# One transformer block on one core: a new order of copies, ranks and matmul groups, and scatter-adds that skip pad rows

## The chip, the core and the metric

The kernel runs on one core of a Trainium2 chip. Its engines each take their instructions in order: TensorE (PE, with PEld for its weight loads), VectorE (DVE), ScalarE (ACT), GpSimd (POOL) and SyncE (SP), which issues most of the DMAs. The metric is the device time of one execution in microseconds (us). Before the change the median of three runs is 501.59 us (500.37 to 501.96).

## What is computed

```python
x = x + tanh(g_xattn) * attention(layernorm(x), ctx)      # x: 4 x 512 x 512
x = x + tanh(g_ffn) * moe(layernorm(x))

def attention(p, c):
    kv = c @ W_k.T + b_k
    sim = (p @ kv) @ kv.T * 512 ** -0.5
    sim = (sim - mean(sim)) * rsqrt(var(sim) + 1e-6) * gamma + beta
    return softmax(sim)

def moe(x):                                                # 2048 tokens of 512
    scores = softmax(x @ gate_weight.T)                    # 8 experts
    w, i = top_k(scores, 2);  w = w / sum(w)
    y = sum over the two experts of w * (silu(x @ g.T) * (x @ u.T)) @ d.T     # hidden width 352
    return y + (silu(x @ sg.T) * (x @ su.T)) @ sd.T        # shared expert, hidden width 704
```

All is float32. The kernel does the products of the experts with each operand split into two float16 parts, high and low, and three products for each pair (`PRODUCTS`).

## The kernel before

**Two parts.** The first part works through the 2048 tokens in eight pairs of 128-row tiles (`NPAIR = 8`). It computes attention, the router and the shared expert, and splits the weights of the eight experts, which arrive in 64 eighths (`load_eighth` on SP, `split_eighth` for the high half on ScalarE, `weight_low` for the low half on VectorE, L843). Four staging buffers hold the eighths, so that each load waits for the `weight_low` four eighths earlier. Each token row is written to its two slots in DRAM (`scatter`, L491). The second part, the slot loop, works through 39 slot tiles of 128 rows sorted by expert (`SLOT_TILES`): SP fetches a tile in four pieces (`regroup`), VectorE transposes it, TensorE multiplies gate, up and down, and GpSimd adds the rows to the output in DRAM with an indirect DMA (L546). With these inputs 36 of the 39 tiles hold tokens and three are spare. A slot without a token is a pad row, whose index points to one of 128 rows behind the real output. A table made by `slot_order` on VectorE (`add_after`) says how many earlier scatter-adds each one has to wait for.

**One step of the first part.** `step(m)` stands once for each engine, and each engine goes through its own copy in the written order; semaphores join them. In step m the shared expert of pair m is computed in three thirds (gate into `g_ps` or `xt_ps`, up into `u_ps`, both L1335), beside the attention of pairs m+1 and m+2. The second product of pair m-1 (`pair_down`, L1376 and L1394, 17 matmuls for each of two tiles) is done in step m too. TensorE's order is: gate 0, up 0, both downs of pair m-1, router logits, gate 1, up 1, token transposes, gate 2, token transposes, similarities, up 2, ranks (`router_ranks`, L1324 and L1325).

The hidden values of a third go through all the other engines: ScalarE's tanh (`third_tanh`, L673), VectorE's products (`third_gate`, L851 to L859, and `third_hidden`, L868 or L871), ScalarE's high half (`third_high`, L683 to L687), and the low half on GpSimd (`third_low_half`, L455 and L460). One half of the last chunk has its low half on VectorE (`half_low_half`, L878), which VectorE does in the step after, behind `attention_add` and `third_gate(m, 0)`. `pair_down` waits for it:

```python
for j in range(FULL - 1):          # 4 chunks, 12 matmuls
    chunk(j, j == 0)
pe.wait_ge(hidden_low, THIRDS * m + 3)
pe.wait_ge(half_low, m + 1)
chunk(FULL - 1, False)             # 3 matmuls, and 2 behind them
```

`third_up` waits for the `third_hidden` of the third before (`hidden_ready`), since both use `u_ps`.

**ScalarE's step** has `norm` (L606, L615), which waits for VectorE's L969, and behind it, in step 0, the last key copy (`prep_xkv(3)`) and the squares of the similarities (`square_sims`, L585). VectorE's L918 waits for the squares, GpSimd's root (L472) for L918, and VectorE's L931 for the root. The step ends with `exp_router`, `third_high(m, 2)` and one `split_eighth`.

**The junction.** Ahead of the slot loop TensorE waits for the last `weight_low`. SP loads the last eighth, stores one output tile, and loads the last rows of x1 once that store has landed; the regrouping of the second slot tile stands behind that.

Of the kernel before, what the change touches and what calls it, by code (L numbers as in the profile page):

```python
# [7 lines left out]
E, F, TOPK = 8, 352, 2  # L8
FS = 2 * F
P = 128  # L10
T = B * I
# [38 lines left out]
def flamingo_block(nc, x, xT, ctxT, wkT, bk, gates, gamma, beta, gwT, ssrc, wsrc, out):  # L50
# [16 lines left out]
    with ctx:  # L67
# [205 lines left out]
        def _(sp):  # L273
# [125 lines left out]
            regroup(0, 0)  # L399
            load_eighth(i + 6)  # L400
            load_eighth(i + 7)
            store_out(NPAIR - 2, 1)
            load_eighth(i + 8)
            load_x1(NPAIR - 1, 1)
            regroup(1, 1)
            load_meta(0, 0)
# [20 lines left out]
        def _(pool):  # L427
# [96 lines left out]
            def slot_step(s, r):  # L524

                if not (isinstance(s, int) and s == SLOT_TILES):
                    hidden_low_half(SHARED_UNITS + s, r)
                if not (isinstance(s, int) and s == 0):
                    if isinstance(s, int) and s == 2:
                        pool.wait_ge(order_ready, 1)  # L530
                    if not (isinstance(s, int) and s < 3):
                        earlier = [pool.value_load(add_after[0:1, p, ds(s - 1, 1)], min_val=16, max_val=16 * TABLE)
                                   for p in range(2)]
                    pool.wait_ge(rows_ready, NTILE + s)
                    if isinstance(s, int) and s == 1:

                        pool.wait_ge(out_stored[0], 16 * NPAIR)
                        pool.wait_ge(out_stored[1], 16 * NPAIR)
                    elif isinstance(s, int) and s == 2:
                        pool.wait_ge(rows_added[0], 16)  # L540
                    else:
                        for p in range(2):
                            pool.sem_inc(pool_held, 1)
                            pool.wait_ge(rows_added[p], earlier[p])
                    pool.sem_inc(pool_held, 1)
                    pool.indirect_dma_start(  # L546
                        out=out, out_offset=bass.IndirectOffsetOnAxis(meta[:, 1 - r, 0:1].bitcast(i32), 0),
                        in_=rows[:, 1 - r, :], in_offset=None, compute_op=ALU.add).then_inc(rows_added[1 - r], 16)

            slot_steps(pool, slot_step)  # L550

# [1 line left out]
        def _(act):  # L553
# [145 lines left out]
            def step(m):  # L699
                n, i, c = m + 1, STEP_FIRST[m], STEP_CHUNKS[m]  # L700
                split_eighth(i)
                if m:
                    third_tanh(m, 0)
                for u in range(1, c - 4):
                    split_eighth(i + u)
                norm(n)
                if m == 0:
                    prep_xkv(3)
                if n + 1 < NPAIR:
                    square_sims(n + 1)  # L710
                third_high(m, 0)
                split_eighth(i + max(c - 4, 1))
                third_tanh(m, 1)
                for u in range(max(c - 3, 2), c - 1):
                    split_eighth(i + u)
                tokens_out(n, 0)
                third_high(m, 1)
                third_tanh(m, 2)
                tokens_out(n, 1)
                if n + 1 < NPAIR:  # L720
                    exp_sims(n + 1)
                exp_router(m)
                third_high(m, 2)
                split_eighth(i + c - 1)

            act.wait_ge(constants_made, 10)
            act.activation(table[:, :], half_m[:, :], ACT.Tanh)
# [62 lines left out]
        def _(dve):  # L790
# [275 lines left out]
            def slot_order():  # L1066
# [3 lines left out]
                settle()  # L1070
                tick(dve.tensor_reduce(tab[:, 3, :], past_tiles, AX.X, ALU.add))
                settle()
                tick(dve.tensor_tensor(iota_s[:, :], iota_s[:, :], tab[:, 3, :], ALU.subtract))
                settle()
                tick(dve.scalar_tensor_tensor(iota_s[:, :], tab[:, 0, :], float(E), iota_s[:, :], ALU.is_ge, ALU.mult))
                settle()
                for p in range(2):
                    tick(dve.scalar_tensor_tensor(add_after[:, p, :], iota_s[:, :], float(1 - p), tab[:, 3, :],
                                                  ALU.add, ALU.add))
                settle()  # L1080
                tick(dve.tensor_scalar(add_after[:, :, :], add_after[:, :, :], 1, None, ALU.arith_shift_right))
                settle()
# [113 lines left out]
            third_hidden(m, 2)  # L1196
            weight_low(i + 7)
            half_low_half(m)
            shared_out(m - 1, 1)
            weight_low(i + 8)  # L1200
            weight_low(i + 9)
            dve.wait_ge(tables_ready, 1)
            slot_tokens_out(0, 0)
# [39 lines left out]
        def _(pe):  # L1243
# [153 lines left out]

            def step(m):
                third_gate(m, 0)
                third_up(m, 0)  # L1400
                if m:
                    pair_down(m - 1, 0)
                    pair_down(m - 1, 1)
                else:
                    prep_keys(3)
                    sims(2)
# [8 lines left out]
                if m + 3 < NPAIR:  # L1415
                    sims(m + 3)
                third_up(m, 2)
                router_ranks(m)

            def warm(count):  # L1420

# [67 lines left out]
            pair_down(m, 0)  # L1489
            pair_down(m, 1)  # L1490
            pe.wait_ge(tables_ready, 1)
            pe.wait_ge(eighth_low, EXPERT_CHUNKS)

            def slot_step(s, r):
                U = SHARED_UNITS + s
                last, first = isinstance(s, int) and s == SLOT_TILES, isinstance(s, int) and s == 0
                if not last:
                    w = expert(s)
                    pe.wait_ge(tokens_left, s + 1)
                    pe.wait_ge(hidden_ready, U)  # L1500
                    up_or_gate(g_ps, GATE, slots_t[:, r, :, :, :], w).then_inc(gate_ready, 1)
                    up_or_gate(u_ps, UP, slots_t[:, r, :, :, :], w, range(UP_FIRST))
# [75 lines left out]
```

## Time and profile before

| | |
|---|---|
| median of three runs | 501.59 us (500.37 to 501.96) |
| the profiled execution's own time | 500.54 us |
| its span, first to last instruction | 498.6 us |
| mean granted TensorE clock | 0.985 of 2.4 GHz |
| TensorE matmuls busy | 462.7 us (93%) |
| VectorE busy | 348.9 us (70%) |
| ScalarE, GpSimd busy | 182.3 us (37%), 184.1 us (37%) |

The span is one execution, taken by the hardware profiler; the remaining 1.9 us of its own time lie around it. Step 0 runs from about 43 us, a later step starts every 27.3 us, and the slot loop starts at 254 us. In the timelines a row gives start and length in us, engine, line, operation, the tiles written and read, the count, and in brackets the idle time of the engine before it with what ended that.

### The profile page before, as it was taken

The numbers are of one execution on the slowest core, as the hardware profiler recorded it, in microseconds if no ns is written. First come the engines' busy times: TensorE is split into PE (matmuls) and PEld (weight loads), VectorE is DVE, ScalarE is ACT, GpSimd is POOL, SyncE is SP. The second block draws the span as 40 slices with busy tenths as digits, with TensorE's granted clock in tenths as the row PEclk, the third lists the DMA queues.
The fourth block names the chain that finished last, engine by engine and source line by source line (L and its number), as shares of the span: only waits on it lengthen the run. The fifth ranks groups of instructions, "written<-read, shape, count | busy, mean of one in ns | idle before, by whom it ended". The sixth has DMA issues, their size and how long they took to land.

```text
span 498.6 us, 11953 instructions
## 1 busy us (share of the span) xinstructions
PE 462.7 (93%) x3364; PEld 303.4 (61%) x3365; DVE 348.9 (70%) x786; ACT 182.3 (37%) x370; POOL 184.1 (37%) x184
## 2 busy tenths in 40 slices
PE   6989789898989898999979999999999999999991
PEld 5556548575766666696636566556666666566650
DVE  2579799898989899898965556665565666555540
ACT  2686646475665564654421111111111111111110
POOL 2011317161533425265302334433433444344342
PEclk9999999999999999999989999999999999999996
DMA  7992247585858665578754544455564455555533
GB/s 242 414 407 89 88 151 239 167 274 178 268 167 277 206 212 175 176 226 280 223 144 68 86 85 86 85 90 97 88 107 87 85 86 88 92 98 98 95 44 43
DMA packets 59134, 77.43 MB, mean 155 GB/s; under 512 B 12000, under 2 KB 32096, under 8 KB 58592
## 3 DMA queue, kind: packets, MB, share of 16 engines
q1 hardware_dynamic: 50928, 58.17, 38.1%
q0 software_dynamic: 8176, 18.88, 20.1%
q8 instruction: 17, 0.28, 0.2%
q14 instruction: 13, 0.11, 0.1%
HBM read 47.06 MB, written 29.96 MB: 154 GB/s over the span
## 4 chain that ended last, share of the span: by engine, by line
PE 56%; DVE 27%; issue 5%; ACT 4%; POOL 4%; DMA 2%; POOLq 0%; DVEq 0%; ACTq 0%
PE d_ps L1471 15%; PE g_ps L1454 14%; PE u_ps L1454 14%; DVE wr L843 5%; PE d_ps L1376 3%; PE sim_ps L1462 3%; POOL slots_d L491 2%; DVE wr L952 2%; DVE mask L993 2%; PE g_ps L1335 2%; PE u_ps L1335 2%; DVE stats_x L959 2%; DVE wr L938 2%; DVE wr L931 2%; DVE stats_x L907 1%
## 5 line engine op out<-in xcount | busy, mean ns | idle before, releaser
L546 POOL DMA_INDIRECT out<-rows,meta x39 | 60.7, 1558 | 70.1 <-DMA out<-rows,meta 37.4
L1454 PE MATMUL u_ps<-wr,slots_t 128*128 x468 | 83.5, 316 | 0.0
L1471 PE MATMUL d_ps<-wr,stage 128*128 x351 | 82.1, 380 | 0.3 <-DVE stage L894 0.3
L1454 PE MATMUL g_ps<-wr,slots_t 128*128 x468 | 76.9, 315 | 3.0 <-issue 2.0
L1235 DVE TENSOR_SCALAR rows<-d_ps,meta,ffn_gate 128x512 f32<-128x512 f32 x39 | 31.6, 810 | 53.9 <-PE d_ps L1471 37.0
L1454 PEld LDWEIGHTS g_ps<-wr,slots_t 128*128 128x128 f16 x468 | 45.5, 98 | 33.5 <-issue 8.6
L1335 PE MATMUL u_ps<-ring,ws 128*128 128x256 f16 x480 | 56.4, 273 | 7.5 <-DVE act_h L871 7.4
L466 POOL TENSOR_TENSOR stage<-act_h,stage 128x352 f16<-128x352 f32 x39 | 32.9, 843 | 81.8 <-ACT stage L697 81.8
L697 ACT ACTIVATE stage<-act_h 128x352 f16<-128x352 f32 x39 | 19.4, 496 | 114.5 <-DVE act_h L888 114.5
L1454 PEld LDWEIGHTS u_ps<-wr,slots_t 128*128 128x128 f16 x468 | 44.7, 99 | 21.0
L1335 PEld LDWEIGHTS u_ps<-ring,ws 128*128 128x128 f16 x480 | 46.3, 98 | 17.1 <-DVE act_h L871 8.8
L1471 PEld LDWEIGHTS d_ps<-wr,stage 128*128 128x128 f16 x351 | 34.3, 98 | 36.5 <-issue 0.4
L1376 PE MATMUL d_ps<-ws,hid_t 128*128 128x512 f16 x240 | 54.7, 379 | 0.3 <-POOL hid_t L460 0.3
L843 DVE SCALAR_TENSOR_TENSOR wr<-stage,wr 128x544 f16<-128x544 f32 x64 | 47.3, 755 | 9.9 <-ACT wr L661 9.7
L894 DVE COPY stage<-sim_ps 128x768 f16<-128x768 f16 x39 | 21.7, 558 | 39.8 <-PE sim_ps L1462 35.5
L1173 DVE STREAM_TRANSPOSE slots_t<-ring 128x1024 f16<-128x1024 f16 x39 | 48.2, 1235 | 1.1 <-DMA ring<-slots_d 1.1
L695 ACT ACTIVATE act_h<-g_ps 128x352 f32<-128x352 f32 x39 | 18.1, 463 | 78.9 <-PE g_ps L1454 78.9
L661 ACT ACTIVATE wr<-stage 128x544 f16<-128x544 f32 x64 | 39.3, 647 | 12.9 <-DMA stage<-wsrc 12.9
L491 POOL DMA_INDIRECT slots_d<-wr,slot_of x32 | 34.0, 1061 | 20.6 <-DVE wr L1026 14.2
L1376 PEld LDWEIGHTS d_ps<-ws,hid_t 128*128 128x128 f16 x240 | 23.2, 98 | 27.1 <-POOL hid_t L460 0.8
L1335 PE MATMUL g_ps<-ring,ws 128*128 128x256 f16 x288 | 35.1, 281 | 0.2 <-ACT ring L624 0.2
L1335 PE MATMUL xt_ps<-ring,ws 128*128 128x256 f16 x288 | 33.4, 273 | 0.0
(196 smaller groups left out, 611.8 us busy)
## 6 DMA issues: line engine op xcount, KB each, us to landing
stage<-wsrc SPq DMA_DIRECT2D x64, 272.0 KB, 3.4
ring<-slots_d SPq DMA_DIRECT2D x156, 64.0 KB, 2.9
wr<-ssrc SPq DMA_DIRECT2D x4, 1088.0 KB, 18.1
wr<-xT SPq DMA_DIRECT2D x4, 1024.0 KB, 12.7
wr<-x SPq DMA_DIRECT2D x8, 512.0 KB, 5.7
x_d<-wr SPq DMA_DIRECT2D x16, 256.0 KB, 4.5
rows<-x_d SPq DMA_DIRECT2D x16, 256.0 KB, 4.3
out<-rows SPq DMA_DIRECT2D x16, 256.0 KB, 3.3
```

The source lines that it names most:

```text
L466: pool.tensor_tensor(act_hl[:, p, 1, 0:F], act_h[:, p, 0:F], act_hl[:, p, 0, 0:F], ALU.subtract)\
L491: pool.indirect_dma_start(out=slots_d, out_offset=bass.IndirectOffsetOnAxis(slot_of[:, m, c, t:t + 1], 0), in_=slot_rows(m, fp32)[:, t, :] ...
L546: pool.indirect_dma_start(out=out, out_offset=bass.IndirectOffsetOnAxis(meta[:, 1 - r, 0:1].bitcast(i32), 0), in_=rows[:, 1 - r, :], in_of ...
L661: act.activation(wr[:, e, 0, u * CHUNK:(u + 1) * CHUNK], stage[:, i % STAGES, :], ACT.Copy, scale=WSCALE)\
L843: dve.scalar_tensor_tensor(w[:, 1, :], stage[:, i % STAGES, :], WSCALE, w[:, 0, :], ALU.mult, ALU.subtract).then_inc(eighth_low, 1)
L894: dve.tensor_copy(act_t[:, p, :, :, :], ht_v).then_inc(hidden_left, 1)
L1173: dve.transpose(slots_t[:, r, :, :, :].rearrange("p s c (b j) -> p b (s c) j", b=Q), grouped[:, r, :].rearrange("p (b k j) -> p b k j", b= ...
L1235: dve.tensor_scalar(rows[:, 1 - r, :], d_ps[:, 1 - r, :], w, ffn_gate[:, 0:1], ALU.mult, ALU.mult)\
L1335: mm = pe.matmul(ps, ws[:, b, at + c * stride:at + c * stride + P], ring[:, m % 2, :, a, c, :], start=(c == 0 and i == 0), stop=(c == HC - ...
L1376: mm = pe.matmul(d_ps[:, t, :], hid_t[:, a * FULL + j, cols], ws[:, b, SDOWN + j * H:SDOWN + (j + 1) * H], start=(first and i == 0), stop= ...
L1454: mm = pe.matmul(ps[:, 0:F], xs[:, a, c, :], w[:, b, at + c * F:at + (c + 1) * F], start=(c == 0 and i == 0), stop=(c == HC - 1 and i == 2))
L1471: mm = pe.matmul(d_ps[:, p, :], act_t[:, p, a, c, :], w[:, b, DOWN + c * H:DOWN + (c + 1) * H], start=(c == 0 and i == 0), stop=(c == FC - ...
```

## The change

- **SP:** the load of the last eighth stands ahead of one output store instead of behind it.
- **GpSimd:** the scatter-add gets a bound on its row index, so that pad rows are left out; in `slot_order` two instructions that made the spare tiles wait for one another are gone.
- **ScalarE:** in step 0 the last key copy and the squares come before `norm`; at the end of every step the last `split_eighth` comes before `third_high(m, 2)`.
- **VectorE:** in the last step one `weight_low` comes before an output add.
- **TensorE:** the ranks of pair m-1 move from the end of step m-1 behind the first gate of step m, and the first down of pair m-1 from behind the first up to ahead of it. The last step keeps its order. The wait for the last weights moves behind the register load that picks the first tile's expert.

```diff
             load_eighth(i + 7)
+            load_eighth(i + 8)
             store_out(NPAIR - 2, 1)
-            load_eighth(i + 8)
...
-                        in_=rows[:, 1 - r, :], in_offset=None, compute_op=ALU.add).then_inc(rows_added[1 - r], 16)
+                        in_=rows[:, 1 - r, :], in_offset=None, bounds_check=T - 1, oob_is_err=False,
+                        compute_op=ALU.add).then_inc(rows_added[1 - r], 16)
...
-                norm(n)
                 if m == 0:
                     prep_xkv(3)
-                if n + 1 < NPAIR:
+                    square_sims(n + 1)
+                norm(n)
+                if 0 < m < NPAIR - 2:
                     square_sims(n + 1)
...
                 exp_router(m)
+                split_eighth(i + c - 1)
                 third_high(m, 2)
-                split_eighth(i + c - 1)
...
-                tick(dve.tensor_tensor(iota_s[:, :], iota_s[:, :], tab[:, 3, :], ALU.subtract))
-                settle()
-                tick(dve.scalar_tensor_tensor(iota_s[:, :], tab[:, 0, :], float(E), iota_s[:, :], ALU.is_ge, ALU.mult))
-                settle()
                 for p in range(2):
-                    tick(dve.scalar_tensor_tensor(add_after[:, p, :], iota_s[:, :], float(1 - p), tab[:, 3, :],
-                                                  ALU.add, ALU.add))
+                    tick(dve.tensor_scalar(add_after[:, p, :], tab[:, 3, :], float(1 - p), None, ALU.add))
...
             half_low_half(m)
+            weight_low(i + 8)
             shared_out(m - 1, 1)
-            weight_low(i + 8)
...
                 third_gate(m, 0)
+                if m:
+                    router_ranks(m - 1)
+                if m:
+                    pair_down(m - 1, 0)
                 third_up(m, 0)
                 if m:
-                    pair_down(m - 1, 0)
                     pair_down(m - 1, 1)
...
                 third_up(m, 2)
-                router_ranks(m)
+                if m == NPAIR - 2:
+                    router_ranks(m)
...
             pe.wait_ge(tables_ready, 1)
-            pe.wait_ge(eighth_low, EXPERT_CHUNKS)
...
                     w = expert(s)
+                    if first:
+                        pe.wait_ge(eighth_low, EXPERT_CHUNKS)
                     pe.wait_ge(tokens_left, s + 1)
```

## Rows read from the trace of the kernel before

**Rows 1.** The page: the chain that ended last, by engine.
```profile
PE 56%; DVE 27%; issue 5%; ACT 4%; POOL 4%; DMA 2%; POOLq 0%; DVEq 0%; ACTq 0%
```

**Rows 2.** Windows: length, busy time and instructions of each engine, clock, DMA.
```profile
111.60:138.90 27.30, 25.48 (x213) 18.35 (x212) 24.66 (x69) 15.87 (x35) 11.36 (x11) 1.00 0.70 230
...
193.50:212.00 18.50, 16.51 (x123) 10.72 (x122) 16.50 (x42) 10.43 (x24) 4.84 (x5) 0.91 0.52 165
```

**Rows 3.** Timeline of TensorE in the third step.
```profile
118.79 2.80 PE L1335 MATMUL u_ps<-ring,ws 128*128 128x256 f16 x24 [1.36 <-DVE act_h L871]
121.42 3.40 PE L1376 MATMUL d_ps<-ws,hid_t 128*128 128x512 f16 x15
```

**Rows 4.** Timeline of VectorE in the third step.
```profile
120.07 0.75 DVE L843 SCALAR_TENSOR_TENSOR wr<-stage,wr 128x544 f16<-128x544 f32 x1 [1.33 <-ACT wr L661]
...
123.23 0.42 DVE L878 TENSOR_TENSOR hid_t<-act_h,hid_t 64x256 f16<-64x256 f32 x1
...
126.08 0.69 DVE L868 SCALAR_TENSOR_TENSOR act_h<-act_h,u_ps 128x512 f32<-128x512 f32 x1
127.00 0.16 DVE L969 SCALAR_TENSOR_TENSOR x_shift<-moments_x,x_r 128x2 f32<-128x2 f32 x1 [0.23 <-POOL x_r L477]
```

**Rows 5.** Timelines of ScalarE and GpSimd at the start of the third step.
```profile
118.76 0.42 ACT L686 ACTIVATE hid_t<-act_h 64x256 f16<-64x256 f32 x1
...
119.39 1.19 ACT L661 ACTIVATE wr<-stage 128x544 f16<-128x544 f32 x2
...
119.56 0.67 POOL L460 TENSOR_TENSOR hid_t<-act_h,hid_t 128x256 f16<-128x256 f32 x1 [5.82 <-ACT hid_t L687]
```

**Rows 6.** Timeline of TensorE: three idle times and the matmuls behind them.
```profile
64.86 2.79 PE L1335 MATMUL u_ps<-ring,ws 128*128 128x256 f16 x24 [1.94 <-DVE act_h L871]
...
196.45 0.18 PE L1324 MATMUL misc<-both,slots_t 128*128 128x16 f16 x1 [1.99 <-DVE before L1000]
...
196.56 4.45 PE L1335 MATMUL g_ps<-ring,ws 128*128 128x256 f16 x24
...
253.97 2.60 PE L1454 MATMUL g_ps<-wr,slots_t 128*128 x12 [2.03 <-issue]
```

**Rows 7.** Timelines of step 0: ScalarE, VectorE, GpSimd.
```profile
47.22 0.81 ACT L606 ACTIVATE wr<-wr,x_shift,x_r 128x512 f32<-128x512 f32 x1 [3.11 <-DVE x_shift L969]
...
52.03 0.16 DVE L918 SCALAR_TENSOR_TENSOR sims_q<-sims_squares,x_term 128x2 f32<-128x2 f32 x1 [1.96 <-ACT slots_t L585]
53.02 1.63 DVE L843 SCALAR_TENSOR_TENSOR wr<-stage,wr 128x544 f16<-128x544 f32 x1 [0.83 <-ACT wr L661]
...
55.18 1.40 DVE L931 SCALAR_TENSOR_TENSOR wr<-sim_ps,sims_r,wr 128x512 f32<-128x512 f32 x2
...
52.92 1.16 POOL L455 TENSOR_TENSOR hid_t<-act_h,hid_t 128x512 f16<-128x512 f32 x1
```

**Rows 8.** Timelines of step 6: TensorE and VectorE.
```profile
200.84 2.78 PE L1335 MATMUL u_ps<-ring,ws 128*128 128x256 f16 x24
...
205.15 0.42 DVE L878 TENSOR_TENSOR hid_t<-act_h,hid_t 64x256 f16<-64x256 f32 x1
```

**Rows 9.** The junction: chain (start, length), and VectorE's timeline.
```profile
247.87 3.45 DMA stage<-wsrc
...
252.77 1.21 issue
...
255.25 1.25 DVE L1173 STREAM_TRANSPOSE slots_t<-ring 128x1024 f16<-128x1024 f16 x1 [1.12 <-DMA ring<-slots_d]
```

**Rows 10.** The end: chain, and the timeline of VectorE and GpSimd.
```profile
483.94 0.82 DVE rows L1235
...
485.74 4.41 DMA out<-rows,meta
...
487.95 0.81 DVE L1235 TENSOR_SCALAR rows<-d_ps,meta,ffn_gate 128x512 f32<-128x512 f32 x1 [2.73 <-PE d_ps L1471]
490.95 1.55 POOL L546 DMA_INDIRECT out<-rows,meta  x1 [3.65 <-DMA out<-rows,meta]
```

## The prediction

> **What bounds the kernel now.** I read the chain that ended last first [rows 1]: no one engine sets the time. From 254 us on, the slot loop is TensorE back to back, and no edit touches that loop's matmuls. So what the change is worth is decided in the eight steps before it, at the junction between steps and slots, and in the last tiles. Next the windows [rows 2]: a steady step lasts 27.30 us and holds 25.48 of TensorE and 24.66 of VectorE work, so both engines are nearly full and only waits can tell which one leads. The timelines of the third step tell it. TensorE waits 1.36 us ahead of the first up group, for VectorE's L871 [rows 3]; the rest of its 1.82 us of idle time (27.30 - 25.48) is the wait ahead of the rank matmuls. VectorE's own waits are 1.33 us for ScalarE's last weight split and 0.23 us for GpSimd's root [rows 4]; otherwise its queue runs through, so its written order sets the period, and TensorE has the slack.
>
> **TensorE's new order, with ScalarE's swap (steps 1 to 6).** Ranks and the first down now stand ahead of the first up. The old wait is filled with work, but the down has a wait of its own: after 12 of its 17 matmuls (15 take 3.40 us [rows 3], so 12 end some 2.6 us after the start) it needs `half_low`, which VectorE gives only with L878, ended at 123.65 [rows 4]. Before, the down reached that point at 121.42 + 2.6 = 124.0, just behind it. Now it gets there about 3 us sooner, and what stands queued behind the waiting matmul is the up group; VectorE's L868 waits for that.
>
> The swap on ScalarE helps: the last split no longer stands behind `third_high` (two pieces from 118.76 on) but starts as soon as the router's exponentials end, some 0.2 us ahead of those: near 118.58 for 119.39, 0.81 us earlier [rows 5]. VectorE's 1.33 us wait shrinks to about 0.5, and L878 ends at 122.84. From there: 0.06 to start, 1.1 for the five matmuls left, 2.78 for the up group, which gives 126.8 for L868. By its own queue VectorE would be there at 126.08 - 0.81 = 125.27, so it now waits 1.53 us. In that time GpSimd's root arrives, so L969 follows 0.62 us after L868's start instead of 0.92: 0.3 back. Sum per step: -0.81 + 1.53 - 0.3 = +0.42, and L969 leads on to norm, the token transposes and the rest, so everything moves with it. Steps 2 to 5: **+1.7 us**. Step 1 has no wait of VectorE for a split to win back: 1.53 - 0.3 = **+1.2**. In step 6, L878 ended at 205.57 and the up group started at 200.84 [rows 8]; now L878 comes 0.81 earlier, at 204.76, and the up 1.16 behind it, at 205.9, with one down (3.7 us) already done: 205.9 - 200.84 - 3.7 = **+1.4**, and TensorE works without a stop from there into step 7, so all of it counts. Bounds: 0 per step if L878 is early enough; 1.2 if the swap wins nothing.
>
> A rule speaks against the swap. GpSimd's L460 (0.67 us at 119.56 [rows 5]) moves about 0.4 us later, to where VectorE now does its next instructions. A VectorE instruction met by GpSimd arithmetic is slow in this trace: one L843 took 1.63 us beside GpSimd's L455 [rows 7], 0.75 at 120.07 [rows 4]. The Trainium skill (GPSIMD Engine Reference, Specifications) says that GpSimd shares its SBUF interfaces with VectorE and contends with instructions that have two SBUF inputs, and L952, two such, stands there. By it some 0.2 us per step go back, 1 us in all.
>
> **TensorE's clock.** The new idle time comes in one piece. A step of 27.72 us with 25.48 of work leaves 2.2 us, up to 2.6 when the tails that the busy figure counts twice are taken off; in step 6 it is longer, as step 5 has no similarity matmuls to fill the time. In this trace, after idle times of 1.99 and 2.03 us TensorE ran at its lower level of 1.2 GHz: after the first of them 24 matmuls took 4.45 instead of 2.78 us, and the granted clock of that stretch is 0.91; after 1.94 us it did not [rows 2, 6]. The price is 4.45 - 2.78 = 1.67 us, and it falls on the remaining down matmuls and the up group, for which VectorE already waits. I charge step 6, the longest idle, and two of steps 3 to 5: **+5.0 us**. Step 2's idle is shorter (its predecessor's period is), and in step 1 the slow matmuls would run where the down still waits. Bounds: 0, and all six steps, 10.0.
>
> **Step 0.** ScalarE idles 3.11 us ahead of the norm at 47.22 and does the last key copy and the two squares after it; VectorE's L918 waits 1.96 us for those [rows 7]. Done in the idle time, they free 1.9 us of ScalarE behind the norm: the next split, and so L843 at 53.02, comes at 51.2, and ends at 51.9 if it no longer meets GpSimd's L455. With one L851 (0.7) behind it L931 starts at 52.5 rather than 55.18. GpSimd's root, done by 52.9 after L918 at 52.03, comes earlier with L918. **-2.7 us**; bounds 1.9 (the ScalarE time alone) and 2.8.
>
> **The junction.** The last `weight_low` that a load waits for moves ahead of one 0.75 us output add, so the last eighth load (247.87, and 3.45 to land) is issued 0.6 us sooner; TensorE's register load no longer follows its wait for the weights, which was most of the 1.21 us between the wait's end (252.77) and 253.97 [rows 6, 9]. The first tile could start 1.6 us earlier, at full clock. But the output store now stands behind that load and its add is 0.7 us later; the next row load waits for that store, and the second tile's regrouping stands behind it, for which VectorE waited 1.12 us already [rows 9]. I take **-0.7**; bounds 0 and -1.6.
>
> **Scatter-adds.** Inside the loop they are covered by TensorE's period; a longer instruction for the check would be, too. With these inputs 36 of 39 tiles hold tokens, so the last three scatter-adds move nothing and wait for no other of the three. The last one started at 490.95, released by the landing of the one before; its rows were ready at 488.76. The one before it started 0.98 us after its rows (484.76, 485.74) [rows 10], so now 489.74: -1.2. Landing took 4.41 us, of which 1.55 is GpSimd's own instruction; a scatter without rows saves between 0 and 2.86, and I take the middle, 1.5. Together **-2.7**; bounds -4.1, and +0.4 if the check doubled the instruction. By the Trainium skill (DMA: Bandwidth & Descriptors, Anatomy of one DMA — SWDGE (gpsimd) path) a DMA costs about 2 us fixed plus bytes over 436 GB/s, so an estimate for 256 KB less is 0.6 and not 1.5: then the sum would be 0.9 worse. The two instructions less in `slot_order` (0.2 us each) stand in VectorE's idle time of the first tile: nothing.
>
> **Sum.** -2.7 + 1.2 + 1.7 + 1.4 + 5.0 - 0.7 - 2.7 = +3.2 us on the profiled execution's 500.54, 503.7. That execution lies 1.05 under the median of the runs, so I forecast 501.59 + 3.2 = 504.8, slower by 0.6%. About 0.3%, 1.5 us, is what a measurement of this kernel can tell from no change.
>
> **Rivals.**
> 1. The clock stays at 2.4 GHz through the new idle times. For it: 1.94 us did nothing. Against it: 1.99 and 2.03 did. Then +3.2 - 5.0 = -1.8, 499.8: faster by 0.36%, on the other side. It decides from about one slow step: 1.8 us of clock loss is zero change. Chance 0.20, half of it within 0.3%.
> 2. The end gives only its 1.2, or nothing, as skipped rows cost as much as moved ones: +4.7 to +5.9, about 507. For it: half of the landing time is not seen as data. Chance 0.12.
> 3. The clock falls in all six steps: +8.2, 509.8. Against it: step 2's idle is under 1.94. Chance 0.10.
> 4. The down doesn't wait, as L878 comes some 3 us sooner than I place it. Then the steps win 0.81 each: -2.7 - 5 x 0.81 - 0.7 - 2.7 = -10, 491. Against it: L878 stands behind L952, which needs the last exponentials. Chance 0.08.
>
> My forecast keeps 0.50; its own range is 502 to 508, so a fifth of that, and half of rival 1, lie within 0.3%. Faster is the other half of rival 1 and rival 4, 0.18; same 0.20; slower the rest, 0.62. The range from 499.5 to 509.0 leaves out rival 4 and most of rival 3.
>
> **What would show it.** In steps 2 to 6: five down matmuls after an idle time of 2 us or more that ends with L878, a wait of VectorE's L868 for the up group, no 1.33 us wait ahead of the last L843, a step of 27.7 us at full clock and 29.4 otherwise, PEclk under 1.0 there. L931 of step 0 near 52.5. The last scatter-add 1 us after its rows. I am wrong if L868 does not wait, if the clock row stays at 1.00, or if the instruction itself grows past GpSimd's idle time.

## The result and the profile after

The changed kernel takes 514.43 us (513.60 to 516.13) where the kernel before takes 501.77: a ratio of 1.0246, 95% interval 1.0200 to 1.0293. It is slower by 12.7 us; forecast were 3.2, and the range ended at 509.0. The profiled execution took 514.64 us with a span of 512.8, 14.2 longer than the span before. 1.2 of these lie ahead of every edit (step 0's `x_shift` starts at 48.23 us instead of 47.03; runs 5, 8, 9 and 13 to 17, which change nothing ahead of it, have 47.7 to 49.5), so 13.0 are to be explained. All comparisons are of fast executions; the one profile that fell in a slow one, experiment 11's, is not read. Line numbers moved by one to three: L880 is the `half_low` subtraction (L878 before), L870 `third_hidden` (L868), L971 `x_shift` (L969), L1373 and L1391 the downs, L1332 gate and up.

First the windows of steps 1, 3, 5 and of the stretch from the wait in step 6 on (length, busy time of TensorE, its weight loads, VectorE, ScalarE, GpSimd, then clock, DMA share, GB/s).

```profile
57.00:84.30 27.30, 23.25 (x181) 15.85 (x180) 23.17 (x60) 13.64 (x30) 9.51 (x10) 0.87 0.41 130
...
111.60:138.90 27.30, 24.43 (x190) 16.83 (x189) 23.11 (x66) 15.14 (x33) 9.14 (x10) 0.94 0.64 206
...
166.20:193.50 27.30, 24.43 (x207) 17.70 (x206) 24.23 (x63) 15.13 (x33) 11.36 (x11) 1.00 0.61 198
212.00:238.00 26.00, 25.27 (x236) 19.58 (x237) 20.53 (x70) 12.06 (x24) 11.07 (x11) 0.91 0.57 186
```

Where [rows 2] had 1.00 in the third step, there is 0.94: TensorE ran part of it at 1.2 GHz. VectorE, 24.66 us busy there before, has 23.11, so the written order of VectorE no longer sets the period; it waits. The timelines of TensorE, VectorE and GpSimd in that step say for what.

```profile
121.10 0.73 DVE L845 SCALAR_TENSOR_TENSOR wr<-stage,wr 128x544 f16<-128x544 f32 x1 [0.51 <-ACT wr L662]
121.75 0.67 POOL L460 TENSOR_TENSOR hid_t<-act_h,hid_t 128x256 f16<-128x256 f32 x1 [6.15 <-ACT hid_t L688]
121.93 0.52 DVE L951 TENSOR_SCALAR coef<-rsum,gates_t 128x2 f32<-128x2 f32 x1
...
124.53 0.42 DVE L880 TENSOR_TENSOR hid_t<-act_h,hid_t 64x256 f16<-64x256 f32 x1
...
125.09 1.44 PE L1373 MATMUL d_ps<-ws,hid_t 128*128 128x512 f16 x3 [2.87 <-DVE hid_t L880]
126.33 1.06 PE L1391 MATMUL d_ps<-ws,hid_t 128*128 128x512 f16 x2
127.18 3.15 PE L1332 MATMUL u_ps<-ring,ws 128*128 128x256 f16 x24
...
130.43 0.69 DVE L870 SCALAR_TENSOR_TENSOR act_h<-act_h,u_ps 128x512 f32<-128x512 f32 x1 [2.96 <-PE u_ps L1332]
131.04 0.15 DVE L971 SCALAR_TENSOR_TENSOR x_shift<-moments_x,x_r 128x2 f32<-128x2 f32 x1
```

Read it as the prediction's chain: the split's wait is down to 0.51 us (1.33 in [rows 4]); the down stands 2.87 us for L880; its last five matmuls run at half speed (1.06 for the two that take 0.59 at full clock); the up group follows; L870 waits 2.96 us for it, and L971 comes 0.61 behind L870 instead of 0.92. Next the same place in steps 1, 5 and 6.

```profile
64.67 5.96 PE L1373 MATMUL d_ps<-ws,hid_t 128*128 128x512 f16 x15 [4.05 <-issue]
...
184.30 0.81 PE L1373 MATMUL d_ps<-ws,hid_t 128*128 128x512 f16 x3 [2.87 <-DVE hid_t L880]
...
212.41 1.44 PE L1373 MATMUL d_ps<-ws,hid_t 128*128 128x512 f16 x3 [4.63 <-DVE hid_t L880]
...
214.49 3.85 PE L1332 MATMUL u_ps<-ring,ws 128*128 128x256 f16 x24
```

Step 1 waits 4.05 us and then takes 5.96 us for 15 matmuls, against 3.40 in [rows 3]. The profile names no releaser there; in the program the down waits there for its weights' low half, and the last piece of that on VectorE (L838) ends at 64.57, 0.10 us ahead of it. Step 5 idles as long as step 3 and keeps its clock. Then the junction, VectorE, SP and TensorE.

```profile
258.99 0.74 DVE L902 SCALAR_TENSOR_TENSOR rows<-d_ps,ffn_gate,rows 128x512 f32<-128x512 f32 x1
...
259.75 0.34 SPq L321 DMA_DIRECT2D out<-rows  x1
263.49 0.33 SPq L316 DMA_DIRECT2D rows<-x_d  x1
264.60 1.88 SPq L372 DMA_DIRECT2D ring<-slots_d  x4
...
264.40 1.96 PE L1455 MATMUL g_ps<-wr,slots_t 128*128 x12 [0.70 <-DVE wr L845]
...
268.93 1.25 DVE L1170 STREAM_TRANSPOSE slots_t<-ring 128x1024 f16<-128x1024 f16 x1 [1.94 <-DMA ring<-slots_d]
...
271.48 3.52 PE L1455 MATMUL g_ps<-wr,slots_t 128*128 x12 [3.32 <-DVE act_h L890]
```

The first tile's gate starts 0.70 us behind its last weights and at full clock, as planned ([rows 6]: 2.03 idle, 2.60 us). But the second tile's tokens are late, their transpose holds up the products behind it on VectorE, TensorE idles 3.32 us, and the second gate runs at 1.2 GHz. In the loop and at its end, TensorE's gates (one per tile), then VectorE's last row and GpSimd's last scatter-add:

```profile
392.05 1.95 PE L1455 MATMUL g_ps<-wr,slots_t 128*128 x12
397.90 1.96 PE L1455 MATMUL g_ps<-wr,slots_t 128*128 x12
404.26 2.00 PE L1455 MATMUL g_ps<-wr,slots_t 128*128 x12 [0.34 <-issue]
...
503.30 0.81 DVE L1232 TENSOR_SCALAR rows<-d_ps,meta,ffn_gate 128x512 f32<-128x512 f32 x1 [2.73 <-PE d_ps L1472]
505.17 1.55 POOL L546 DMA_INDIRECT out<-rows,meta  x1 [2.46 <-issue]
```

A tile takes 5.85 us, or 6.36 where TensorE waits ahead of a gate for nothing that the profile shows. The last scatter-add starts 1.06 us after its rows (2.19 in [rows 10]), yet from its start to the end of the span it is 7.63 us, against 498.6 - 490.95 = 7.65 before.

The table cuts both spans at the same instructions (`x_shift` of each step, the last L880, the first and last row of the slot loop). The clock's part is the difference to the kernel with filler below, whose steps hold 2.4 GHz.

| part | predicted | measured |
|---|---|---|
| step 0 | -2.7 | -2.7 |
| step 1, wait | +1.2 | +1.1 |
| steps 2 to 5, wait and swap | +1.7 | +3.1 |
| step 6, wait | +1.4 | +0.8 |
| clock, steps 1 to 6 | +5.0 | +6.6 |
| step 7 | 0 | +1.4 |
| junction | -0.7 | +1.2 |
| slot loop | 0 | +2.6 |
| end | -2.7 | -1.15 |
| sum | +3.2 | +13.0 |

### The profile page after: what moved, and what is told of

Same layout as the page of the kernel before. It is cut to its first block, busy times and chain, and to the rows that moved or that the text cites. A ratio compares the mean times of both kernels' runs of the same rounds, so it can differ in the third digit from the quotient of the medians.

```text
span 512.8 us, 11989 instructions
## 1 busy us (share of the span) xinstructions
PE 470.1 (92%) x3364; PEld 305.6 (60%) x3365; DVE 350.5 (68%) x784; ACT 182.7 (36%) x370; POOL 184.7 (36%) x184
## 4 chain that ended last, share of the span: by engine, by line
PE 62%; DVE 22%; ACT 5%; issue 4%; POOL 3%; DMA 1%; SPq 0%; POOLq 0%; DVEq 0%; ACTq 0%
PE d_ps L1472 15%; PE g_ps L1455 14%; PE u_ps L1455 13%; PE u_ps L1332 6%; PE d_ps L1373 5%; DVE wr L845 3%; PE sim_ps L1463 2%; DVE wr L954 2%; DVE mask L995 2%; POOL slots_d L491 2%; ACT wr L593 2%; DVE wr L940 2%; PE g_ps L1332 2%; DVE act_h L870 2%; DVE wr L933 1%
## 5 line engine op out<-in xcount | busy, mean ns | idle before, releaser
L1455 PE MATMUL g_ps<-wr,slots_t 128*128 x468 | 78.2, 317 | 5.3 <-DVE act_h L890 3.3
L1455 PE MATMUL u_ps<-wr,slots_t 128*128 x468 | 82.4, 313 | 0.0
L1373 PE MATMUL d_ps<-ws,hid_t 128*128 128x512 f16 x240 | 59.2, 398 | 19.6 <-DVE hid_t L880 15.2
L1332 PE MATMUL u_ps<-ring,ws 128*128 128x256 f16 x480 | 59.1, 281 | 0.3 <-DVE act_h L873 0.3
L1332 PEld LDWEIGHTS u_ps<-ring,ws 128*128 128x128 f16 x480 | 48.3, 101 | 12.1 <-issue 4.5
L1373 PEld LDWEIGHTS d_ps<-ws,hid_t 128*128 128x128 f16 x240 | 23.1, 100 | 48.6 <-issue 26.0
L845 DVE SCALAR_TENSOR_TENSOR wr<-stage,wr 128x544 f16<-128x544 f32 x64 | 45.7, 730 | 4.4 <-ACT wr L662 4.2
L1332 PE MATMUL g_ps<-ring,ws 128*128 128x256 f16 x288 | 33.4, 273 | 0.2 <-ACT ring L625 0.2
L1332 PE MATMUL xt_ps<-ring,ws 128*128 128x256 f16 x288 | 33.4, 273 | 0.0
```

Source lines behind the costliest of these rows:

```text
L845: dve.scalar_tensor_tensor(w[:, 1, :], stage[:, i % STAGES, :], WSCALE, w[:, 0, :], ALU.mult, ALU.subtract).then_inc(eighth_low, 1)
L1332: mm = pe.matmul(ps, ws[:, b, at + c * stride:at + c * stride + P], ring[:, m % 2, :, a, c, :], start=(c == 0 and i == 0), stop=(c == HC - ...
L1373: mm = pe.matmul(d_ps[:, t, :], hid_t[:, a * FULL + j, cols], ws[:, b, SDOWN + j * H:SDOWN + (j + 1) * H], start=(first and i == 0), stop= ...
L1455: mm = pe.matmul(ps[:, 0:F], xs[:, a, c, :], w[:, b, at + c * F:at + (c + 1) * F], start=(c == 0 and i == 0), stop=(c == HC - 1 and i == 2))
```

## The experiments

Each kernel is compared with the kernel before in the same sitting. My theory was the table: separate losses, of which the moved down is the largest. The rival was one common cause, a clock that falls somewhere in any case.

**1. TensorE's order alone.** The kernel before with the diff's hunk on ranks and downs, nothing else.

```diff
+                if m:
+                    router_ranks(m - 1)
+                    pair_down(m - 1, 0)
                 third_up(m, 0)
-                    pair_down(m - 1, 0)
...
-                router_ranks(m)
+                if m == NPAIR - 2:
+                    router_ranks(m)
```

> The kernel before with TensorE's new step order alone (ranks and the first down ahead of the first up). Theory (the down waits for half_low, the up group and VectorE's L868 wait behind it, and the long idle drops the clock): all of the loss and more, since the gains of the other edits (step 0, the split swap, the end) are missing: 513 to 519 us, an idle time of 2 us or more ahead of L878's release in steps 2 to 6. Rival (the loss sits in the other edits, above all GpSimd and VectorE meeting after the swap): within 2 us of before, 500 to 504.

519.68 us, ratio 1.0347 (1.0303 to 1.0390): more than the whole change. Its third step, TensorE:

```profile
130.58 1.10 PE L1376 MATMUL d_ps<-ws,hid_t 128*128 128x512 f16 x3 [3.41 <-DVE hid_t L878]
...
132.32 3.79 PE L1335 MATMUL u_ps<-ring,ws 128*128 128x256 f16 x24
```

Without the swap the wait is longer, 3.41 us, and a step lasts 30.3.

**2. All but the moved down.** The changed kernel with `pair_down(m - 1, 0)` back behind `third_up(m, 0)`.

> The changed kernel with only the first down put back behind the first up group; ranks stay moved, all other edits stay. Theory: faster than before, 495 to 499 us (step 0 -2.7, the swap some -0.8 in each of five steps, the end -1.2, the junction 0 to +2). Rival (swap, junction or scatter-adds at fault): 505 us or more.

501.95 us, 1.0005 (0.9984 to 1.0027). So the moved down costs 12.5 us here, but the other edits don't give the 4 to 6 us expected. They do up to step 6: its steps last 26.72 us, and its last `x_shift` stands at 203.92, 5.0 us ahead of before. Of this 5.4 are lost in step 7 and the junction (first slot row 0.4 behind before), and 2.7 more in the slot loop.

**3. Filler in the down's wait.** The changed kernel with matmuls whose result the down overwrites, ahead of the first down.

```diff
+                if t == 0 and 0 < m < NPAIR - 2:
+                    for _ in range((0, 8, 12, 12, 12, 20)[m]):
+                        pe.matmul(d_ps[:, 0, :], id16[:, :], ws[:, 0, 0:512], start=True, stop=True)
...
```

In step 1, 18 such matmuls stand ahead of the down's wait for its weights.

> The changed kernel with matmuls added whose results are overwritten (18, 8, 12, 12, 12, 20 of 512 columns at the start of the first down of steps 1 to 6), so that TensorE works where it now idles; nothing of the computation changes. Theory: the order costs by its wait and, on top, by the clock; the clock's part in the changed kernel's trace is 1.5 us in each of steps 1, 3, 4 and 2.2 in step 6, some 6.5 us, so 506 to 510 us, and no matmul of the steps at half speed. Rival 1 (the clock is only a symptom, VectorE's queue sets the time anyway): 513 to 516. Rival 2 (the clock is all of it): 500 to 503.

508.46 us, 1.0140 (1.0114 to 1.0165): 6 us of the loss are clock. TensorE and VectorE in its third step, then the window:

```profile
123.95 0.81 PE L1373 MATMUL d_ps<-ws,hid_t 128*128 128x512 f16 x3 [0.26 <-DVE hid_t L880]
...
125.02 2.78 PE L1332 MATMUL u_ps<-ring,ws 128*128 128x256 f16 x24
...
127.91 0.69 DVE L870 SCALAR_TENSOR_TENSOR act_h<-act_h,u_ps 128x512 f32<-128x512 f32 x1 [1.59 <-PE u_ps L1332]
```

```profile
111.60:138.90 27.30, 27.04 (x219) 18.90 (x217) 24.12 (x67) 15.96 (x33) 10.64 (x11) 1.00 0.67 225
```

The matmuls run at full clock, L870 still waits 1.59 us, and a step lasts 28.08, against 26.72 in run 2: this is the price of the wait alone.

**4. The low half early.** The changed kernel with `half_low_half(m - 1)` ahead of `attention_add(n)` on VectorE.

> The changed kernel with VectorE's half_low_half moved ahead of attention_add, so that the down's wait ends some 2.5 us sooner; TensorE's new order stays. Theory: no idle time over 1 us in the steps, no clock drop, no wait of L868 for the up group: 493 to 499 us, at or under the variant with the down put back. Rival (the order itself costs, whatever releases the down, as the up group comes 3.7 us later): 505 us or more.

505.20 us, 1.0054 (1.0026 to 1.0083). In steps 2 to 5 L870 no longer waits and a step lasts 26.9 us, though TensorE still waits for L880, 1.5 to 1.7 us in steps 3 to 5; in steps 1 and 6 L870 keeps a wait of 1.69 and 0.67 us. 9 us are won, but 2.7 stay, and the time lies where the rival put it. It is not in the steps (from step 0's `x_shift` to step 6's this run is 3.0 us shorter than before): experiments 5 to 9 take the other edits one by one, and 10 decides on the rival.

**5 to 8. Single edits on the kernel before.** 5, scatter-adds with both edits (bounds check and shorter waits):

```diff
-                        ... in_offset=None, compute_op=ALU.add)
+                        ... in_offset=None, bounds_check=T - 1, oob_is_err=False, compute_op=ALU.add)
...
-                    tick(dve.scalar_tensor_tensor(add_after[:, p, :], iota_s[:, :], float(1 - p), tab[:, 3, :],
+                    tick(dve.tensor_scalar(add_after[:, p, :], tab[:, 3, :], float(1 - p), None, ALU.add))
```

> Before with the scatter edits alone (pad rows skipped; each scatter waits by the real tiles only). Theory: these edits are what lengthens the loop over the tiles. Between the eighth tile's scaled rows and the last tile's, the changed kernel and the one without the moved down each lost 2.5 to 2.8 us against before, the kernel with only the PE order lost 0.7. Then the last rows come some 2.5 us later than before, the last scatter starts 1.06 us after its rows instead of 2.19, and the time is about 1.4 us over the kernel before: 502 to 503.5. Rival: the loop's small gaps come from the edits ahead of the loop (the reordered copies or the state in which the loop is entered). Then the last rows keep their place and only the 1.1 us at the end shows: 499.5 to 500.5.

502.68 us, 1.0044 (1.0023 to 1.0066).

6, step 0 alone:

```diff
                 if m == 0:
                     prep_xkv(3)
+                    square_sims(n + 1)
+                norm(n)
```

> Before with the reordered step 0 on ScalarE alone. Theory: the 2.7 us that step 0 wins (the x_term and sims chain comes 2.7 us earlier there, in the changed kernel) is carried through all steps, since every later step keeps its period of 27.3 us: x_shift of every later step some 2.7 us earlier and 498 to 499.5 us. Rival: it is given back where the step loop ends, as in the kernel without the moved down, where 5.0 us of lead at the last step's x_shift was 1.6 at the gate behind it; then 500 to 501.5.

499.65 us, 0.9970 (0.9947 to 0.9993): 1.5 us, where the trace has the 2.7 us of step 0 (23.60 instead of 26.32 from its `x_shift` to step 1's).

7, the swap alone:

```diff
+                split_eighth(i + c - 1)
                 third_high(m, 2)
-                split_eighth(i + c - 1)
```

> Before with the swap of the eighth's split and the third high half on ScalarE alone. Theory: the period of a step falls from 27.3 to 26.7 us (the kernel without the moved down showed 26.73; its swap is the one edit inside these steps besides the ranks), and four to five such steps give 2.3 to 2.9 us at the last step's x_shift; what follows depends on where the clock falls in the step before the last: 498 to 500.5. Rival: without the ranks moved, PE's rank matmuls wait in the old place and hold the period at 27.3: 501 to 502.

499.33 us, 0.9968 (0.9951 to 0.9985); its steps last 26.72 us, so the ranks have no part in that.

8, the junction's three edits:

```diff
+            load_eighth(i + 8)
             store_out(NPAIR - 2, 1)
-            load_eighth(i + 8)
...
+            weight_low(i + 8)
             shared_out(m - 1, 1)
-            weight_low(i + 8)
...
-            pe.wait_ge(eighth_low, EXPERT_CHUNKS)
                     w = expert(s)
+                    if first:
+                        pe.wait_ge(eighth_low, EXPERT_CHUNKS)
```

> Before with the edits around the end of the shared part alone (the last eighth's load ahead of the output store on SP, its low half ahead of the output add on DVE, PE's wait for all eighths moved behind the expert's register read). Theory: the first tile's gate starts 0.7 us earlier and at full clock, but the store lands later behind the moved load, so the second tile's tokens arrive later, DVE's transpose of them waits 2 to 2.5 us and blocks the act_h product behind it, the second gate starts 1 us later than before or more, and the slow clock moves into the second tile: rows of the first tile 0.5 to 1.5 us later, 501.5 to 503. Rival (the prediction): the junction gives 0.7 us: 500 to 501.

504.40 us, 1.0062 (1.0044 to 1.0081). More than the theory's 503; the rival, which was the prediction's own term, falls.

**9 and 15. What lengthens the loop.** 9 has the bounds check with the old waits; 15 has it so wide that nothing is skipped (`bounds_check=T + P - 1`).

> Before with the bounds check on the scatters alone: pad rows are skipped, but each scatter keeps the waits of before. With both scatter edits the pieces of PE idle at the start of the loop's odd tiles (period of a tile 5.86 us, up to 6.44) came to 2.8 us instead of 0.5, and the last scatter started 1.1 us sooner. Theory: skipping the pad rows lengthens the loop, whatever the waits: last rows some 2 us later than before and no gain at the end, 502.5 to 504. Rival: the shorter waits do it (scatters set closer), then the loop keeps its length: 500.5 to 502.

502.83 us, 1.0041 (1.0017 to 1.0065).

> Before with the bounds check on the scatters set so wide that no row is left out. Theory (the form): the bounded scatter itself lengthens the start of the loop's odd tiles, so the loop keeps the excess of 2.8 us over a period of 5.86 us, while the last scatter waits for the landing as before: 502.5 to 504. Rival (the skipped rows): with the pad rows written the loop is as before, excess 0.5 to 1.5 us, 501 to 502.

501.92 us, 1.0007 (0.9982 to 1.0032), where the rival put it: it is the skipped rows and not the form. The intervals of runs 9 and 15 overlap, so this rests on the traces as well. I add up by how much the last 36 periods of a tile, from gate to gate, exceed 5.86 us. With rows skipped this gives 2.8 to 5.0 us (the changed kernel 3.1, runs 2 to 5 and 9: 3.2, 4.5, 5.0, 2.8, 2.8), with all rows written 0.5 to 1.8 (before 0.5, run 15 0.8, the eleven others whose profile is read). Most of it stands at the odd tiles, where TensorE's loop jumps back. TensorE in run 9:

```profile
361.05 1.95 PE L1455 MATMUL g_ps<-wr,slots_t 128*128 x12
367.42 1.95 PE L1455 MATMUL g_ps<-wr,slots_t 128*128 x12 [0.35 <-issue]
```

Run 9 also starts its last scatter-add early, at 492.33, 1.05 us after its rows, though it has the old waits: a scatter without rows lands sooner. The scatter-adds from 470 us on, run 9, from issue to landing (an estimate of the trace for each; minimum, median, maximum):

```profile
DMA to landing us min/median/max: 2.7/2.7/4.9
```

In the kernel before the same row reads:

```profile
DMA to landing us min/median/max: 4.4/4.5/5.0
```

**10. The steps' edits with the low half early,** without scatter and junction edits: step 0, swap, ranks, moved down, and the early low half of run 4.

> The changed kernel without its scatter edits and without the edits around the end of the shared part, and with the low half that the first down needs moved ahead of the attention sum on DVE: what is left are step 0, the swap, the ranks and the first down ahead of the up group. Theory (the parts add): 505.2 us with those edits, less 3.1 for the junction and 2.2 for the scatters, so 499.5 to 501.5. Rival: the parts share one loss (clock drops that move from one place to the next), and it stays at 503 to 505.

500.18 us, 0.9968 (0.9942 to 0.9993): the parts add within their intervals, and run 4's missing microseconds were the scatter's and the junction's.

**11 and 12. The edits that pay.** 11 is step 0 and the swap. 12 adds nine matmuls ahead of the slot loop, whose result the first gate overwrites:

```diff
+            for _ in range(9):
+                pe.matmul(g_ps[:, :], id16[:, :], ws[:, 0, 0:512], start=True, stop=True)
             pe.wait_ge(tables_ready, 1)
```

> Before with the reordered step 0 and the swap, the two edits that were faster alone (0.997 and 0.9968 of before). Theory: the leads add ahead of the junction (2.7 and 2.3 to 2.9 us at the last step's x_shift less the different starts), the first slot tile stays slow: 498 to 499 us. Rival: the stretch behind the steps takes the second lead back, as each lost half of its lead there: 499.3 to 500.3.

497.14 us, 0.9899 (0.9877 to 0.9921), more than the two single gains together. Run 10 has these two edits and on top the ranks, the moved down and its early low half; it is 3.0 us slower, and the intervals lie apart. So the moved down costs time even with its low half early. From step 0's `x_shift` to step 6's run 10 takes 159.3 us, run 2, which has the down in its old place, 156.1. Of this difference 1.9 us are in step 1, where the down waits for its weights, and 0.8 in step 6. TensorE in run 10:

```profile
64.32 5.08 PE L1378 MATMUL d_ps<-ws,hid_t 128*128 128x512 f16 x15 [4.05 <-issue]
...
200.98 1.44 PE L1378 MATMUL d_ps<-ws,hid_t 128*128 128x512 f16 x3 [2.43 <-DVE hid_t L879]
```

> Step 0 and the swap, with nine 512-column matmuls into g_ps between the last shared down and the first slot tile's gate; their result is overwritten by the gate's start and used by nothing. Theory: PE's idle 2.0 to 2.3 us there lets the clock fall to 1.2 GHz and costs 1.7 us in the first tile (gate and up 2.60 + 3.03 us instead of 1.96 + 1.95); with the filler both run at 2.4 GHz, the second gate starts 4.6 us behind the first instead of 6.3, and the time is 1.4 to 1.7 us under the kernel without filler: 496.5 to 498. Rival: the second tile waits for its tokens anyway, and 0 to 0.5 us are left.

496.06 us, 0.9885 (0.9861 to 0.9909), the lowest median of the study. Its first two tiles:

```profile
250.33 1.96 PE L1455 MATMUL g_ps<-wr,slots_t 128*128 x12
252.13 1.95 PE L1455 MATMUL u_ps<-wr,slots_t 128*128 x12
254.97 1.96 PE L1455 MATMUL g_ps<-wr,slots_t 128*128 x12 [0.88 <-DVE act_h L889]
```

The second gate starts 4.64 us behind the first, against 6.32 before: 1.7 us in this trace. The two times differ by 1.1 us with intervals that overlap, so how much of it the filler is worth stays between.

**13, 14, 16 to 18. The junction taken apart.** 13 has SP's order alone, 14 VectorE's, 16 both, 17 TensorE's moved wait alone; 18 is run 12 with the moved wait and five matmuls instead of nine.

> Before with the one swap on SP: the last eighth's load ahead of the output store. Theory: the store lands 0.6 us later (4.0 us after its issue instead of 3.4), the x1 load behind it and the second tile's regroup start by as much later; the second gate starts 0.5 to 1 us later than before, relative to the end of the shared downs: 501.5 to 502.5. Rival: this swap carries most of the junction's 3.1 us because the regroup's own landing grows by 1.2 us with it: 503.5 to 504.5.

503.50 us, 1.0046 (1.0010 to 1.0082).

> Before with the one swap on DVE: the low half of an eighth ahead of the output add. Theory: the output add starts 1.0 us later behind the low half, and the store, the x1 load and the regroup that hang on it move by the same 1.0 us: the second tile's transpose is 1.0 us later, 501.5 to 503. Rival: the add's delay is hidden, since the second tile's tokens had slack behind the first tile's up group at 1.2 GHz: 500.5 to 501.5.

501.10 us, 0.9993 (0.9970 to 1.0017).

> Before with the two orders together (SP's store behind the last eighth's load, DVE's output add behind the low half), PE's wait as before. Theory: the two delays share one chain (add, store, landing, x1 load, regroup, transpose): the second tile's transpose starts 12 us behind the last half low instead of 9.2, and it costs 2.5 to 3 us however PE waits: 503.5 to 504.5. Rival: without PE's early first gate the regroup lands in 3.5 us as in the kernels with one order, the transpose starts 10.8 us behind the half low, and 0.3 to 1 us are lost: 501.5 to 502.3.

502.02 us, 1.0001 (0.9983 to 1.0019).

> Before with PE's wait for the last eighth moved behind the first tile's register read, nothing else. Theory: the first gate starts 7.1 us behind the last half low instead of 8.0, its idle falls from 2.0 to 1 us and the clock stays at 2.4 GHz, so the first tile takes 3.9 us instead of 5.6; the second tile's tokens come 9.2 us behind the half low as before, the second gate starts at 12 to 12.6 instead of 14.3: 1.5 to 2.3 us faster, 499 to 500. Rival: the early gate makes the regroup land 1.2 us later, and 0 to 0.7 us are left: 500.3 to 501.2.

501.12 us, 0.9996 (0.9977 to 1.0015).

> Step 0, the swap, PE's moved wait and five overwritten matmuls ahead of it. Theory: as the kernel with nine such matmuls (0.9885 of before), with the first gate up to 0.9 us earlier; the second tile's tokens then set the pace, so 0 to 0.7 us less than that kernel: 495.3 to 496.2. Rival: the regroup's landing is late by 1.2 us as where the gate was early before, and it is 0 to 1 us slower than that kernel: 496.2 to 497.2.

496.37 us, 0.9904 (0.9866 to 0.9942): no better than run 12.

From the timelines, in us behind the last `half_low` subtraction (start to start; "slow" marks a gate at 1.2 GHz):

| kernel | first gate | regroup issued | transpose | second gate | first row |
|---|---|---|---|---|---|
| before | 7.96 slow | 5.73 | 9.24 | 14.28 | 20.47 |
| 13, SP's order | 8.24 slow | 7.35 | 10.84 | 14.55 | 20.75 |
| 14, VectorE's order | 8.19 | 5.86 | 9.37 | 12.83 | 20.02 |
| 16, both | 8.04 | 7.15 | 10.70 | 13.15 | 20.15 |
| 17, TensorE's wait | 6.76 | 5.69 | 9.17 | 11.63 | 18.86 |
| 8, all three | 7.12 | 7.32 | 12.02 | 14.47 slow | 22.33 |

In run 14 the later store lands in 2.5 us instead of 3.4, and nothing is lost; with SP's order (run 13) the store lands 4.0 us after its issue and the regroup starts 1.6 us later. Neither that nor the moved wait is the loss by itself: in this stretch run 13 loses 0.3 us, and runs 16 and 17 are ahead of before. With all three the transpose starts 4.3 to 4.8 us behind the regroup's issue (the changed kernel 4.3, run 2 4.8, run 4 4.4, run 8 4.7), in the other five rows 3.5; in these four the first gate starts 0.2 us ahead of the regroup. That alone does not make it late: run 3 has the same edits and the same 0.2 us, its transpose starts 3.55 us behind the issue, and VectorE waits 1.99 us for the third tile's tokens instead. Why they land later is open.

Run 13's time is where its rival put it, but the rival's reason, a later landing of the regroup, is not in its trace (3.5 us); it is longer than its stretch shows, with a wide interval, and I don't rest anything on it. Run 17's first row comes 1.6 us earlier and its time is the same: from the first to the last row its loop takes 222.70 us instead of 221.47.

## Why the prediction was wrong

**The mechanism of the moved down held.** The down waits for L880, the up group queues behind it, L870 waits for the up group: 1.59 us at full clock (run 3) where 1.53 was forecast. The root, hidden in that wait, gives 0.3 back. What failed in steps 2 to 5 is the gain of the swap, -0.81: alone it shortens a step by 27.30 - 26.72 = 0.58. The rest is in L951, 0.52 us beside GpSimd's L460 where it took 0.23 without it in run 4. The Trainium skill's rule on the SBUF interfaces that GpSimd shares with VectorE (GPSIMD Engine Reference, Specifications) spoke against the swap with an estimate of 0.2 us per step; the trace agrees in size, with 0.3, but not in place: the L952 that the prediction named (L954 here) takes 1.41 us in the third step, 1.42 before. At full clock step 1's term was right, and step 6's too large by 0.6: up to its `x_shift` that step lost no more than the ones ahead of it (28.08 us for 27.30 in run 3).

**The clock term was too small by 1.6 us, in its count.** Steps 3, 4 and 6 fell, as charged, at 1.4, 1.7 and 2.1 us. Step 1 fell as well: the prediction let its slow matmuls run "where the down still waits", but the wait for the weights, 4.05 us, came first, and the 2.6 us more for 15 matmuls stood ahead of the up group. Of rival 3, all six, steps 2 and 5 stayed out.

**The largest miss lies behind the steps.** The prediction had -3.4 us there, the trace has +4.1.

The junction's term, -0.7, named the chain that undid it (add, store, row load, regroup) and then charged only its delay, not that TensorE's earlier start and the later tokens together make a new idle time, with a clock drop in the second tile. The three edits lose 3.1 us by themselves (run 8), 1.9 of them by the first row of its trace. Why the tokens come later than SP's order explains stays open, as said above.

The scatter's term inside the loop, "covered by TensorE's period", failed: from the first to the last row the loop takes 2.2 and 2.3 us more than before in runs 5 and 9, which skip rows, and 0.4 in run 15, which skips none. By what way a scatter-add on GpSimd's queue reaches TensorE's start of an odd tile is not shown; TensorE reads the tile's expert number there, and nothing in the profile releases it.

Of the end's -2.7, the start gave 1.1 of 1.2. The landing did shrink, from 4.4 to 2.7 us in run 9, near the 1.5 assumed; but the span does not end with it. The end came 7.65 us after the last scatter's start with rows, 7.63 without (7.67 in run 9). The Trainium skill (DMA: Bandwidth & Descriptors, Anatomy of one DMA — SWDGE (gpsimd) path) gave an estimate of 0.6 for the smaller transfer; the measured 1.7 is more, and the measurement decides. The order of waits was not what freed the last scatter either, as run 9 has the old one.

Step 7's 1.4 us was in no term. What stands out there is one 128x8 add (L1000) that took 1.61 us, 0.16 elsewhere, with GpSimd's L455 beside it:

```profile
230.16 1.61 DVE L1000 TENSOR_TENSOR before<-before,both 128x8 f16<-128x8 f16 x1
...
230.57 1.17 POOL L455 TENSOR_TENSOR hid_t<-act_h,hid_t 128x512 f16<-128x512 f32 x1
```

The swap alone is enough for it: in run 7 the add behind it takes 1.74 us beside L455, and the same stretch is 1.2 us longer than before.

**Step 0** was right to 0.1 us: L933 starts at 53.67 instead of 55.18 [rows 7], in an execution that began 1.2 later.

```profile
53.67 1.41 DVE L933 SCALAR_TENSOR_TENSOR wr<-sim_ps,sims_r,wr 128x512 f32<-128x512 f32 x2
```

## What to carry to other kernels

A matmul group that is moved ahead of another brings its waits along, and everything queued behind it inherits them: look up the producer's place in the other engine's order first, and move that too (run 4 took back 9 of 12.7 us by one line on VectorE). Then look whether the move pays at all: here it still cost 3 us (run 10 against run 11). Changes that look independent should be run one by one; here two of five paid, and these two alone make a kernel 1.0% faster than before, 1.15% with filler ahead of the slot loop. An earlier start is only worth something if the next input is earlier as well, or it turns into an idle time and a slower clock.

## What the hardware showed that I had not expected

- The length of an idle time alone did not decide whether the clock fell. 2.87 us ahead of the down's last matmuls cost the clock in step 3 and not in step 5; about 2.0 us ahead of the slot loop cost it in run 15 (gate 3.40 us) and not in run 14 (1.97).
- A scatter-add whose rows are all out of bounds landed in 2.7 us instead of 4.4, yet its skipped rows made the loop around it longer: the excess over the period of 5.86 us per tile grew from 0.5 to 1.8 us over the loop to 2.8 to 5.0.
- The slowdown of VectorE beside GpSimd can far exceed the work met: 1.61 us for an add of 128x8 that else takes 0.16. It ended 0.03 us behind the GpSimd instruction beside it (231.77 and 231.74), and so did L951 in the third step (122.45 and 122.42): how long these two took went by how much of the GpSimd instruction was left.
